# Routed experts in a decoder: gate and up weights issued ahead of down weights, and down weights padded to 128 rows

## The chip, the cores and the metric

The kernel runs on one core of a Trainium2 chip. The metric is the device time of one execution in microseconds (us). A core has five engines with instruction streams of their own: TensorE (PE: matmuls; PEld: their weight loads), VectorE (DVE), ScalarE (ACT), GpSimd (POOL) and SyncE (SP), which here issues most of the DMAs. They meet at semaphores only. DMAs issued by SyncE and by GpSimd stand in two queues and are carried out by the same 16 DMA engines.

## What is computed

Two decoder layers over x of 4 x 256 tokens of 256 numbers: attention, cross attention and a feed-forward part in each, with a layer norm after every part. The change touches the first feed-forward part, a sparse layer of 64 experts of which each token takes 6:

```python
topk_w, topk_ids = _grouped_topk(x @ gate_w, bias)
# a token's row goes to slot `pos` of each of its experts, CAP = 48 slots an expert
buf = zeros((E, CAP + 1, H)).at[se, slot].set(x[tok])[:, :CAP]
h = silu(einsum('ech,ehf->ecf', buf, w_gate)) * einsum('ech,ehf->ecf', buf, w_up)   # H = 256, F = 96
out = einsum('ecf,efh->ech', h, w_down)
y = segment_sum(out[se, pos] * valid * w, tok)
shared = silu(x @ ws_gate) * (x @ ws_up) @ ws_down
return y + shared
```

All numbers are float32.

## The kernel before

`build` runs six stages one after the other; each has a block with one hand-written program for each engine, and what stands in a program is run in that order. `routed_experts` is the stage of the change. It takes the 64 experts in 16 groups of four and in 8 blocks of two groups.

Weights: the gate and up weights of a group are one load of 128 rows x 1536 numbers (`load_gate_up`), its down weights one load of 96 rows x 1024 numbers (`load_down`; 96 is F, the dimension summed over in the down product). Both have a ring of `M_RING` = 8 slots in SBUF, so group g uses the slot of group g - 8. Groups 0 to 3 are loaded by `prefetch` in the first stage, the down weights of 4 to 7 in the second, the gate and up weights of 4 to 7 in `routed_experts` ahead of the loop. For groups 8 to 15 SyncE goes through them in turn: it waits until TensorE has done the gate and up matmuls of group g - 8 (semaphore `hidden`), issues the gate and up load, waits until the tail products of that group's block are done (`tails_done`, which counts blocks), and issues the down load.

GpSimd gathers a block's token rows with three indirect DMAs of 128 rows of 256 numbers (`gather(b)`, from `x_rows` into the tile `rows`, L1294), and after the products writes them back with three indirect DMAs (`scatter(b)`, into `placed` in DRAM, L1304). Its order is gather(0), (1), (2), then gather(b + 3) ahead of scatter(b - 1).

TensorE goes through steps i: the `turn` of a block's gathered rows on even i (L931, L934; it waits for that block's gathers), `hidden_of(i - 1)` (gate and up matmuls of one group, L948), `turn_product(i - 2)` (L959), `down(i - 3)` (the down product of the first 32 slots of each expert, L971), and on even i from 4 on `down_tails` of block (i - 4) / 2 (the other 16 slots, L980). ScalarE copies the products out (L1059, L1062). When all 24 scatters have landed SyncE loads the placed rows back (L854), TensorE and VectorE sum them by token, and the layer norm follows; the next stage starts from its result.

Of the kernel before, what the change touches and what calls it, by code (L numbers as in the profile page):

```python
# [26 lines left out]
P = 128  # L27
BATCH, SEQ, DIM, CTX = 4, 256, 256, 64
# [9 lines left out]
M_E, M_K, M_F, M_GROUPS, M_KG, M_SCALE = 64, 6, 96, 8, 4, 2.5  # L38
# [60 lines left out]
class Env:  # L99

    def __init__(self, nc, ctx, at):
        self.nc, self.at = nc, at
        self.x = ctx.enter_context(nc.sbuf_tensor("x", [P, TILES, DIM], F32))
        self.xT = ctx.enter_context(nc.sbuf_tensor("xT", [P, KC, TOKENS], F32))
        self.const = ctx.enter_context(nc.sbuf_tensor("const", [P, sum(n for _, n in at.values())], F32))
# [20 lines left out]
def tools(nc, ctx, tag):  # L127

    own = []

    def clear():
        nc.clear_and_free_semaphores(own)
        nc.all_engine_barrier()  # L133

    ctx.callback(clear)

    def sb(name, shape, dt=F32):
        return ctx.enter_context(nc.sbuf_tensor(f"{tag}_{name}", shape, dt))

    def ps(name, shape, dt=F32):  # L140
        return ctx.enter_context(nc.psum_tensor(f"{tag}_{name}", shape, dt))

    def sem(name):
        own.append(nc.alloc_semaphore(f"{tag}_{name}"))
        return own[-1]
    return sb, ps, sem
# [572 lines left out]
M_Q, M_GROUPS4, M_RING = 4, 16, 8  # L719
M_HEAD, M_TAIL = 32, M_CAP - 32  # L720
# [10 lines left out]
class Experts:  # L731
# [3 lines left out]
    def __init__(self, nc, ctx, a, x_rows, placed):  # L735
        sb, _, sem = tools(nc, ctx, "mw")
        self.a, self.x_rows, self.placed = a, x_rows, placed
        self.w_gu = sb("gu", [P, M_RING, M_Q, 2, KC * M_F])
        self.w_d = sb("d", [M_F, M_RING, M_Q, DIM])
        self.rows = sb("rows", [P, M_TILES, DIM])  # L740
        self.wr, self.bias = sb("wr", [P, KC, M_E]), sb("bias", [P, M_E])
        self.wsg, self.wsu, self.wsd = sb("wsg", [P, KC, M_F]), sb("wsu", [P, KC, M_F]), sb("wsd", [M_F, DIM])
        self.router_loaded, self.shared_loaded, self.cleared, self.filled, self.kept = (
            sem(n) for n in ("router_loaded", "shared_loaded", "cleared", "filled", "kept"))
        held, late = self.rows[:].rearrange("p n c -> p (n c)"), self.w_gu[:, M_EARLY:M_RING, :, :, :].rearrange("p r q u f -> p (r q u f)")
        self.pair_w = [held[:, W_SIZE * n:W_SIZE * n + W_SIZE] for n in range(3)] + [late[:, W_SIZE * n:W_SIZE * n + W_SIZE] for n in range(3)]
        self.pairs_loaded = sem("pairs_loaded")
        self.k_cos, self.k_sin, self.kT = (late[:, TOKENS * n:TOKENS * n + TOKENS] for n in range(3))
        self.gu_loaded, self.d_loaded = ([sem(f"{n}{s}") for s in range(M_RING)] for n in ("gu_loaded", "d_loaded"))
# [27 lines left out]
def routed_experts(nc, env, ew, first, lf, latent_w, pairs):  # L777
# [5 lines left out]
    G, GE, NG = M_GROUPS, M_E // M_GROUPS, M_GROUPS4  # L783
    A, B = slice(0, M_CAP), slice(M_PAD, M_PAIR)
    with ExitStack() as ctx:
        sb, ps, sem = tools(nc, ctx, "me")
# [18 lines left out]
        headT, tailT = sb("headT", [M_F, 2, 4, M_HEAD]), sb("tailT", [M_F, 2, 2, 2, 4 * M_TAIL])  # L805
        op, hp, tp, ht = ps("op", [P, 2, 512]), ps("hp", [P, 2, 512]), ps("tp", [P, 2, 512]), ps("ht", [P, 2, 512])
# [5 lines left out]
        x_turned, xs_copied, hidden, silu_done, prod_done, prod_turned, prod_copied, heads_done, tails_done, heads_kept, tails_kept = (  # L812
            sem(n) for n in ("x_turned", "xs_copied", "hidden", "silu_done", "prod_done", "prod_turned", "prod_copied", "heads_done", "tails_done", "heads_kept", "tails_kept"))
# [19 lines left out]
        with nc.Block() as block:  # L833
            @block.sync
            def _(sp):
                sp.dma_start(lf.area[:], latent_w[OTHERS]).then_inc(last_loaded, 16)
                for n in range(OTHERS):
                    sp.wait_ge(pw_kept, n + 1)
                    sp.dma_start(pairs[n + 1], pw[n % 2]).then_inc(pw_stored[n % 2], 16)
                    if 3 <= n < OTHERS - 1:  # L840
                        for g in FREED[n - 3]:
                            ew.load_gate_up(sp, g)
                for g in range(M_RING, NG):
                    sp.wait_ge(hidden, g - M_RING + 1)
                    ew.load_gate_up(sp, g)
                    sp.wait_ge(tails_done, (g - M_RING) // 2 + 1)
                    ew.load_down(sp, g)
                sp.wait_ge(scattered, 16 * M_TILES)
                for t in range(TILES):
                    r = t % M_GOT  # L850
                    if t >= M_GOT:
                        sp.wait_ge(summed, t - M_GOT + 1)
                        sp.wait_ge(own_added, (M_K - PR) * (t - M_GOT + 1))
                    sp.dma_start(got[:, M_K * DIM * r:M_K * DIM * (r + 1)], ew.placed[P * t:P * t + P, 0:M_K * DIM]).then_inc(got_loaded[r], 16)  # L854
                first.prefetch(sp)

            @block.tensor
            def _(pe):
                pe.wait_ge(ew.router_loaded, 32)
                for t in range(TILES):  # L860
                    for k in range(KC):
                        mm = pe.matmul(op[:, 0, M_E * t:M_E * t + M_E], env.xT[:, k, P * t:P * t + P], ew.wr[:, k, :], start=(k == 0), stop=(k == KC - 1))
                mm.then_inc(routed, 1)
                pe.wait_ge(ew.shared_loaded, 48)
                for w, bank, s in ((ew.wsg, tp, gate_done), (ew.wsu, ht, up_done)):
                    for c in range(2):
                        for k in range(KC):
                            mm = pe.matmul(bank[0:M_F, c, :], w[:, k, :], env.xT[:, k, 512 * c:512 * c + 512], start=(k == 0), stop=(k == KC - 1))
# [37 lines left out]
                for t in range(TILES):  # L906
                    mm = pe.matmul(hp[M_E * (t // 4):M_E * (t // 4) + M_E, 0, P * (t % 4):P * (t % 4) + P], key[:, t, :], env.c("ident"), start=True, stop=True)
# [54 lines left out]
                def down(g):  # L962
                    s, h = g % M_RING, g % 2
                    pe.wait_ge(prod_copied, 2 * g + 2)
                    pe.wait_ge(ew.d_loaded[s], 16 * (g // M_RING) + 16)
                    if g == 0:
                        pe.wait_ge(put_ready, 1)
                    else:
                        pe.wait_ge(heads_kept, g)
                    for e in range(4):  # L970
                        mm = pe.matmul(op[M_HEAD * e:M_HEAD * e + M_HEAD, 0, DIM * h:DIM * h + DIM], headT[:, h, e, :], ew.w_d[:, s, e, :], start=True, stop=True)  # L971
                    mm.then_inc(heads_done, 1)

                def down_tails(b):
                    if b:
                        pe.wait_ge(tails_kept, b)
                    for e in range(2):
                        for at in range(4):
                            s, h = (2 * b + at // 2) % M_RING, at // 2
                            mm = pe.matmul(op[M_HEAD * at:M_HEAD * at + M_HEAD, 1, 0:DIM], tailT[:, b % 2, h, at % 2, M_HEAD * e:M_HEAD * e + M_HEAD],  # L980
                                           ew.w_d[:, s, 2 * (at % 2) + e, :], start=(e == 0), stop=(e == 1))
                    mm.then_inc(tails_done, 1)

                for i in range(NG + 3):
                    if i < NG and i % 2 == 0:
                        turn(i // 2)
                    if 1 <= i < NG + 1:
                        hidden_of(i - 1)
                    if 2 <= i < NG + 2:
                        turn_product(i - 2)  # L990
                    if i >= 3:
                        down(i - 3)
                        if i % 2 == 0:
                            down_tails((i - 4) // 2)
# [2433 lines left out]
def four_experts(w):  # L3428

    return w.reshape(M_GROUPS4, M_Q, w.shape[1], w.shape[2]).transpose(0, 2, 1, 3)  # L3430
# [31 lines left out]
```

## Time and profile before

| | |
|---|---|
| median of 3 runs | 1396.19 us (1394.39 to 1396.74) |
| profiled execution | 1395.58 us, of which the span of the trace is 1393.7 |
| TensorE matmuls busy | 1262.3 us, 91% of the span |
| VectorE, ScalarE, GpSimd busy | 813.6, 547.9 and 521.7 us |
| moved by DMA | 106.57 MB, 76 GB/s over the span |
| gate and up loads | 16, of 768 KB each (786 thousand bytes), median 14.7 us from issue to landing |
| down loads | 16, of 384 KB each (393 thousand bytes), median 11.8 us |

The shares are means over six stages with different limits. In the stage of the change the gate and up matmuls run from 354.0 to 412 us of the span, and SyncE starts to load the placed rows back at 421.5.

### The profile page before, as it was taken

How to read it: one execution, taken by the hardware profiler on the slowest of the kernel's cores; microseconds unless marked ns; L12 is line 12 of the kernel's file. 1: busy time of each engine (PE TensorE's matmuls, PEld its weight loads, DVE VectorE, ACT ScalarE, POOL GpSimd, SP SyncE). 2: the span in 40 equal slices, each digit the busy share in tenths (PEclk: the TensorE clock that was granted, in tenths of full speed). 3: DMA queues.
4: the chain of work that ended last, by engine and by line, in shares of the span. 5: the costliest groups of instructions: out<-in, count | busy, mean ns of one | idle time of the engine just before them, and what ended most of it. 6: DMA issues, size and time to landing. Idle time of an engine off the chain costs nothing. (4 is left out here: it accounts for less than half of the span.)

```text
span 1393.7 us, 25099 instructions
## 1 busy us (share of the span) xinstructions
PE 1262.3 (91%) x9172; PEld 835.1 (60%) x9172; DVE 813.6 (58%) x1828; ACT 547.9 (39%) x1273; POOL 521.7 (37%) x595
## 2 busy tenths in 40 slices
PE   7999999948876787999999977799999989899998
PEld 4868778735545444676777766355555555344487
DVE  5474655557435565776767423587777774733253
ACT  4554647134122666667666331134344352000010
POOL 3453626541751467467577201322222201600010
PEclk9999999959898798999999977899999999999999
DMA  3010029445776202122121110100000206642100
GB/s 133 24 38 15 23 82 306 169 162 225 219 202 198 80 12 34 33 39 41 25 42 23 24 39 1 65 18 22 21 22 29 65 1 178 189 128 72 31 8 23
DMA packets 144167, 106.57 MB, mean 76 GB/s; under 512 B 87872, under 2 KB 130088, under 8 KB 142912
## 3 DMA queue, kind: packets, MB, share of 16 engines
q1 hardware_dynamic: 135904, 88.31, 22.2%
q0 software_dynamic: 4496, 13.33, 3.4%
q10 hardware_dynamic: 3664, 3.55, 0.8%
q8 instruction: 66, 1.08, 0.3%
q14 instruction: 37, 0.30, 0.1%
HBM read 84.16 MB, written 22.35 MB: 76 GB/s over the span
## 5 line engine op out<-in xcount | busy, mean ns | idle before, releaser
L2833 PE MATMUL la_banks<-la_xe,la_f_w 128*128 128x512 f32 x348 | 151.4, 593 | 3.6 <-DVE la_xe L3211 3.6
L2192 DVE SCALAR_TENSOR_TENSOR dh_front<-dh_pj,df_conv,dh_front 128x510 f32<-128x510 f32 x144 | 107.4, 746 | 77.0 <-ACT dh_front L1931 73.3
L3374 POOL TENSOR_TENSOR la_area<-la_area 128x512 f32<-128x512 f32 x48 | 60.3, 1278 | 172.3 <-DVE la_area L3054 151.9
L2833 PEld LDWEIGHTS la_banks<-la_xe,la_f_w 128*128 128x128 f32 x348 | 65.6, 191 | 83.5 <-issue 83.4
L346 POOL TENSOR_TENSOR wa_qkT<-lf_area 128x512 f32<-128x512 f32 x40 | 50.8, 1269 | 97.2 <-DVE lf_area L318 97.2
L3211 DVE TENSOR_TENSOR la_xe<-xT,la_area 128x1024 f32<-128x1024 f32 x29 | 52.6, 1831 | 55.2 <-PE la_banks L2833 48.1
L2951 ACT ACTIVATE la_area<-la_banks,la_nmax 128x256 f32<-128x256 f32 x128 | 58.9, 474 | 58.6 <-DVE la_nmax L3063 58.6
L350 POOL TENSOR_TENSOR mw_gu<-mw_gu,const 128x384 f32<-128x384 f32 x64 | 63.7, 1000 | 29.9 <-ACT mw_gu L381 29.9
L3394 POOL TENSOR_TENSOR la_o_rstd<-la_o_var,la_minus_half 128x1 f32<-128x1 f32 x8 | 6.4, 803 | 164.3 <-DVE la_o_var L3273 164.3
L2959 ACT COPY la_area<-la_banks 128x512 f32<-128x512 f32 x64 | 37.5, 589 | 56.3 <-PE la_banks L2682 56.0
L273 PE MATMUL wa_po<-wa_wo,mw_rows 128*128 128x256 f32 x256 | 56.6, 380 | 0.0
L2886 PE MATMUL la_banks<-la_y,la_area 128*128 128x256 f32 x256 | 56.2, 380 | 0.0
L3063 DVE TENSOR_REDUCE la_nmax<-la_banks 128x4 f32<-128x1024 f32 x32 | 39.1, 1222 | 26.9 <-PE la_banks L2668 26.6
L1645 PE MATMUL dh_pj<-xT,df_w 128*128 128x512 f32 x96 | 50.2, 649 | 3.4 <-PEq L133 3.4
L2886 PEld LDWEIGHTS la_banks<-la_y,la_area 128*128 128x128 f32 x256 | 48.6, 191 | 6.7 <-issue 0.5
L273 PEld LDWEIGHTS wa_po<-wa_wo,mw_rows 128*128 128x128 f32 x256 | 48.2, 191 | 6.1
L3074 DVE TENSOR_SCALAR la_area<-la_area,la_rec 128x256 f32<-128x256 f32 x128 | 50.2, 454 | 1.1
L318 DVE TENSOR_TENSOR lf_area<-wa_swap,const 128x512 f32<-128x512 f32 x40 | 48.1, 1203 | 0.0
L1645 PE MATMUL dh_pj<-xT,dh_w 128*128 128x512 f32 x96 | 47.7, 622 | 0.0
L2635 PE MATMUL la_banks<-xT,lf_area 128*128 128x512 f32 x96 | 45.4, 616 | 2.5 <-PEq L133 2.5
L2635 PE MATMUL la_banks<-xT,la_area 128*128 128x512 f32 x96 | 44.8, 602 | 0.0
L1294 POOL DMA_INDIRECT mw_rows<-x_rows,me_take x24 | 26.3, 1097 | 47.3 <-issue 45.6
(621 smaller groups left out, 3071.7 us busy)
## 6 DMA issues: line engine op xcount, KB each, us to landing
mw_gu<-in_L_ffn_gate_up SPq DMA_DIRECT2D x16, 768.0 KB, 14.7
placed<-mw_rows SPq DMA_DIRECT2D x8, 768.0 KB, 10.6
mw_d<-in_L_ffn_down SPq DMA_DIRECT2D x16, 384.0 KB, 11.8
mw_rows<-placed SPq DMA_DIRECT2D x8, 768.0 KB, 6.3
la_area<-w_table POOLq DMA_DIRECT2D x6, 1024.0 KB, 12.1
pairs<-me_picked SPq DMA_DIRECT2D x7, 704.0 KB, 3.9
la_f_w<-in_L_ffn_q_proj SPq DMA_DIRECT2D x32, 128.0 KB, 2.2
la_f_w<-in_L_ffn_k_proj SPq DMA_DIRECT2D x32, 128.0 KB, 2.4
```

Source lines behind the costliest of these rows:

```text
L273: mm = pe.matmul(po[:, (t + 1) % 2, 0:DIM], encT[:, i, P * t:P * t + P], wos[:, i, :], start=(i == 0), stop=(i == A_G - 1))
L346: pool.tensor_tensor(qkT[:, m, 512 * c:512 * c + 512], t_cos[:, n % 2, :], t_sin[:, n % 2, :], ALU.add).then_inc(rotated, 1)
L350: pool.tensor_tensor(masked[:, u % 3, :], probs[:, u % 2, :], env.c("a_mask"), ALU.mult).then_inc(mask_done, 1)
L1645: mm = pe.matmul(pj[:, n % 2, :], w[a % 2][:, m, k, :], env.xT[:, k, 512 * s:512 * s + 512], start=(k == 0), stop=(k == KC - 1))
L2192: dve.scalar_tensor_tensor(dst, src[:, :, 0:SEQ - j], conv[:, a, m, D_CONV - 1 - j:D_CONV - j], dst, ALU.mult, ALU.add).then_inc(tapped, 1)
L2635: mm = pe.matmul(qb[:, n, :], wabs[i % 2][:, k, n, :], env.xT[:, k, 512 * c:512 * c + 512], start=(k == 0), stop=(k == KC - 1))
L2833: mm = pe.matmul(acc[c][m], f_w[n % SLOTS][:, m, k, :], xe[(n - U) % RING][:, k, :], start=first and k == 0, stop=last and k == KC - 1)
L2886: mm = pe.matmul(o_acc[t % 4], ae[t % RING][:, x, :], f_wo[:, x, :], start=(x == 0), stop=(x == F_E - 1))
L2951: ins = act.activation(e[:, u % 2, a, n, :], sc[bank(j, b)][:, a, n, :], ACT.Exp, bias=nmax[:, a, t:t + 1], accum_out=total[:, a, t:t + 1])
L3074: ins = dve.tensor_scalar(en[:, u % 2, a, n, :], e[:, u % 2, a, n, :], rec[:, a, 2 * b + n:2 * b + n + 1], None, ALU.mult)
L3211: dve.tensor_tensor(xe[(n - U) % RING][:], env.xT[:, :, HALF * c:HALF * c + HALF], wb[c][:, x:x + 1, :].to_broadcast([P, KC, HALF]), ALU.m ...
L3374: pool.tensor_tensor(qrot[:, c, n, :], prod[:, c, 2 * n, :], prod[:, c, 2 * n + 1, :], ALU.add).then_inc(rotated, 1)
```

## The change

Three things. The tile of the down weights, `w_d`, gets 128 partitions instead of 96, and the array in DRAM that it is loaded from is padded by 32 rows of zeros a group; every down load so moves 128 rows. The matmuls read rows 0 to 95 as before. And in SyncE's program the gate and up loads of groups 8 to 15 are issued up to three groups ahead of the down loads, with the down loads of a block's two groups together behind one wait for that block's tails.

```diff
-        self.w_d = sb("d", [M_F, M_RING, M_Q, DIM])
+        self.w_d = sb("d", [P, M_RING, M_Q, DIM])
...
-                for g in range(M_RING, NG):
-                    sp.wait_ge(hidden, g - M_RING + 1)
-                    ew.load_gate_up(sp, g)
+                def next_gate_up(g):
+                    if g < NG:
+                        sp.wait_ge(hidden, g - M_RING + 1)
+                        ew.load_gate_up(sp, g)
+
+                for g in range(M_RING, M_RING + 2):
+                    next_gate_up(g)
+                for g in range(M_RING, NG, 2):
+                    next_gate_up(g + 2)
+                    next_gate_up(g + 3)
                     sp.wait_ge(tails_done, (g - M_RING) // 2 + 1)
                     ew.load_down(sp, g)
+                    ew.load_down(sp, g + 1)
...
-                        mm = pe.matmul(op[M_HEAD * e:M_HEAD * e + M_HEAD, 0, DIM * h:DIM * h + DIM], headT[:, h, e, :], ew.w_d[:, s, e, :], start=True, stop=True)
+                        mm = pe.matmul(op[M_HEAD * e:M_HEAD * e + M_HEAD, 0, DIM * h:DIM * h + DIM], headT[:, h, e, :], ew.w_d[0:M_F, s, e, :], start=True, stop=True)
...
-                                           ew.w_d[:, s, 2 * (at % 2) + e, :], start=(e == 0), stop=(e == 1))
+                                           ew.w_d[0:M_F, s, 2 * (at % 2) + e, :], start=(e == 0), stop=(e == 1))
...
-        "L0_ffn_down": four_experts(given.pop("L0_ffn_w_down")).reshape(M_GROUPS4, M_F, -1),
+        "L0_ffn_down": np.pad(four_experts(given.pop("L0_ffn_w_down")).reshape(M_GROUPS4, M_F, -1), ((0, 0), (0, P - M_F), (0, 0))),
```

On SyncE, in the loop of the routed experts, the program of before has this order for groups 8 to 10 (`mw_gu` are gate and up weights, `mw_d` down weights; a semaphore stands under the name of its first user: `wa_k_rot` is `hidden`, `xc_shift_done` is `tails_done`):

```order
L753 DMA mw_gu<-in_L_ffn_gate_up 128x1536 [waits wa_k_rot]
L757 DMA mw_d<-in_L_ffn_down 96x1024 [waits xc_shift_done]
L753 DMA mw_gu<-in_L_ffn_gate_up 128x1536 [waits wa_k_rot]
L757 DMA mw_d<-in_L_ffn_down 96x1024 [waits xc_shift_done]
L753 DMA mw_gu<-in_L_ffn_gate_up 128x1536 [waits wa_k_rot]
```

It goes on so to group 15. The whole loop of the changed program, groups 8 to 15, in the same place:

```order
L753 DMA mw_gu<-in_L_ffn_gate_up 128x1536 [waits wa_k_rot] x4
L757 DMA mw_d<-in_L_ffn_down 128x1024 [waits xc_shift_done]
L757 DMA mw_d<-in_L_ffn_down 128x1024
L753 DMA mw_gu<-in_L_ffn_gate_up 128x1536 [waits wa_k_rot] x2
L757 DMA mw_d<-in_L_ffn_down 128x1024 [waits xc_shift_done]
L757 DMA mw_d<-in_L_ffn_down 128x1024
L753 DMA mw_gu<-in_L_ffn_gate_up 128x1536 [waits wa_k_rot] x2
L757 DMA mw_d<-in_L_ffn_down 128x1024 [waits xc_shift_done]
L757 DMA mw_d<-in_L_ffn_down 128x1024
L757 DMA mw_d<-in_L_ffn_down 128x1024 [waits xc_shift_done]
L757 DMA mw_d<-in_L_ffn_down 128x1024
```

Four gate and up loads (groups 8 to 11) now stand ahead of the first down load, where it was one; after that two gate and up loads alternate with two down loads that share one wait; and the last four loads are all down loads.

## Rows read from the trace of the kernel before

**Rows 1.** Waits of SyncE's queue, 340 to 440: total us, times, longest

```profile
SPq L854 <- DMA placed<-mw_rows,me_put: 33.7, 1, 33.7
```

**Rows 2.** Waits of TensorE from 353 to 419: total us, times, longest

```profile
PE me_tp L931 <- DMA mw_rows<-x_rows,me_take: 6.1, 2, 3.7
```

**Rows 3.** Timeline of the stage: start, length, engine, line, [idle before, releaser]

```profile
358.19 2.17 PE L948 MATMUL me_hp<-mw_gu,lf_area 128*48 128x192 f32 x16
...
376.76 1.51 PE L948 MATMUL me_hp<-mw_gu,lf_area 128*48 128x192 f32 x16
...
391.20 0.75 PE L931 MATMUL me_tp<-const,mw_rows 128*128 128x128 f32 x4 [2.39 <-DMA mw_rows<-x_rows,me_take]
...
395.31 1.51 PE L948 MATMUL me_hp<-mw_gu,lf_area 128*48 128x192 f32 x16
...
401.43 1.13 PE L931 MATMUL me_tp<-const,mw_rows 128*128 128x128 f32 x4 [3.71 <-DMA mw_rows<-x_rows,me_take]
...
408.18 1.51 PE L948 MATMUL me_hp<-mw_gu,lf_area 128*48 128x192 f32 x16
...
421.50 15.89 SPq L854 DMA_DIRECT2D mw_rows<-placed  x8
```

**Rows 4.** Windows: busy us by engine, then granted clock, DMA share, GB/s

```profile
388.80:391.20 2.40, 0.01 (x3) 0.00 (x1) 0.86 (x4) 0.37 (x1) 1.96 (x2) 1.00 1.00 271
...
401.40:408.20 6.80, 6.78 (x50) 3.77 (x50) 2.36 (x7) 0.70 (x2) 0.29 (x1) 0.56 0.74 224
```

**Rows 5.** Gathers issued in four windows: count, starts, us to landing (min/median/max)

```profile
L1294 POOL DMA_INDIRECT mw_rows<-x_rows,me_take x4: 998/1008/1297, 342.7 to 346.9; - x4
DMA to landing us min/median/max: 4.9/6.3/7.1
L1294 POOL DMA_INDIRECT mw_rows<-x_rows,me_take x3: 997/998/998, 354.7 to 357.3; - x3
DMA to landing us min/median/max: 3.0/5.5/6.0
...
L1294 POOL DMA_INDIRECT mw_rows<-x_rows,me_take x3: 1011/1527/1705, 379.2 to 382.6; - x3
DMA to landing us min/median/max: 8.3/8.6/8.6
L1294 POOL DMA_INDIRECT mw_rows<-x_rows,me_take x3: 1002/1011/1045, 388.9 to 391.6; - x3
DMA to landing us min/median/max: 8.4/8.5/9.8
```

**Rows 6.** Windows with different DMA traffic; the last two columns are share and GB/s

```profile
225.00:240.00 15.00, 15.00 (x119) 14.49 (x118) 5.96 (x20) 12.65 (x25) 9.57 (x11) 1.00 1.01 250
...
270.00:276.00 6.00, 6.00 (x36) 4.74 (x33) 4.44 (x19) 0.52 (x1) 1.01 (x1) 1.00 1.01 421
...
340.00:345.00 5.00, 3.22 (x23) 2.52 (x22) 3.76 (x13) 1.80 (x5) 2.02 (x2) 1.00 1.00 415
368.00:405.00 37.00, 30.90 (x334) 18.64 (x332) 16.95 (x55) 7.81 (x22) 26.67 (x24) 0.94 1.01 288
...
363.00:368.00 5.00, 5.00 (x63) 3.32 (x62) 3.44 (x12) 1.45 (x4) 1.79 (x3) 1.00 0.18 57
```

**Rows 7.** Down loads that SyncE issues from 386 to 388: starts, us to landing

```profile
L757 SPq DMA_DIRECT2D mw_d<-in_L_ffn_down x2: 328/379/430, 386.5 to 387.4; - x2
...
DMA to landing us min/median/max: 18.2/19.9/21.5
```

**Rows 8.** Timeline of GpSimd's last scatters: start, length, [idle before, releaser]

```profile
400.70 0.99 POOL L1304 DMA_INDIRECT placed<-mw_rows,me_put  x1 [0.30 <-issue]
408.48 0.98 POOL L1304 DMA_INDIRECT placed<-mw_rows,me_put  x1 [6.79 <-ACT mw_rows L1059]
...
414.12 0.98 POOL L1304 DMA_INDIRECT placed<-mw_rows,me_put  x1 [1.35 <-ACT mw_rows L1059]
...
419.27 0.98 POOL L1304 DMA_INDIRECT placed<-mw_rows,me_put  x1 [0.31 <-issue]
```

## The prediction

> **What bounds the kernel now.** The page's chain of waits reaches back only to the last third of the span, so the routed experts' stage, which the change touches, has to be judged from its own stretch. First the waits of SyncE: it sits for 33.7 us until the last scatter into `placed` has landed [rows 1], and only then issues the loads of the rows to be summed, at 421.50 [rows 3]. All that follows is made from these sums, so I take a microsecond of the stage for a microsecond of the kernel.
>
> Next, TensorE's own waits in the stage. The largest line is the turn of the gathered rows (`turn`, L931), 6.1 us in two waits, released by the gather DMA [rows 2]; no line of it waits for a weight load. The timeline places them: 2.39 us before the turn of block 6 at 391.20 and 3.71 us before that of block 7 at 401.43 [rows 3]. The windows add the price of the second: the granted clock stays at 1.00 (2.4 GHz) through the idle 388.8 to 391.2, but has 0.56 on average (mostly the lower level of 1.2 GHz) from 401.4 to 408.2 [rows 4]. The same program step, from a turn to the gate and up matmuls two groups on, takes 408.18 - 401.43 = 6.75 us there and 395.31 - 391.20 = 4.11 us after the turn of block 6 [rows 3]: 2.64 us lost to the clock.
>
> Why are gathers late? GpSimd issues them in time; they take long to land. Gathers of 354.7 to 357.4 land in 3.0 to 6.0 us, those of block 6 in 8.3 to 8.6, those of block 7 in 8.4, 8.5 and 9.8 [rows 5]. The last one, issued at 391.6, lands at 401.4, which is when TensorE starts again. Beside them runs SyncE's queue of expert weights: the DMA engines' share is 1.01 from 368 to 405 at 288 GB/s, and only 0.18 in the five microseconds ahead of it [rows 6]. The final down load, issued at 387.4, takes 21.5 us and lands at 408.9 [rows 7].
>
> **The rate is what stands out.** From 270 to 276, with 128-row loads alone, the engines move 421 GB/s, and from 340 to 345, with 128-row gate and up loads, stores and gathers, 415. From 225 to 240, where gate/up loads alternate with 96-row down loads and nothing else of weight runs, it is 250, at the same full share [rows 6]. So a queue with the 96-row loads in it runs at some 60% of what the others reach, without any gather beside it.
>
 Padding alone would then gain nothing, where [rows 6] show 250 for a mix of which two thirds are gate/up, so these are slowed as well; the rows decide.
>
> **The change, part by part.** *Padding.* A gate/up load is 128 x 1536 x 4 bytes = 786 KB; a down load grows from 393 to 524 KB. The eight prefetched down loads are issued in the two stages ahead and are used only in this one: free, with what lies between as cover; without that cover a load's third more would cost a few tenths of a microsecond each. In the loop, SyncE's work after gate/up 8 is 7 x 786 + 8 x 524 = 9.70 MB, before 8.65.
>
> *Order.* Gate/up 9 is freed when TensorE has done group 1, at 358.19 + 2.17 = 360.4, not at 367.6 behind down 8; gate/up 15 when group 7 is done, 376.76 + 1.51 = 378.3 [rows 3], not at 386.9. So the nearly idle 363 to 368 is filled, and the last four down loads alone are issued late. SyncE's new waits for `hidden` hold nothing up: in TensorE's order group 2b+3 comes before the tails of block b, so the `tails_done` wait behind them is still the later one.
>
> *When the queue empties.* GpSimd adds some 131 KB each 1.5 us, 85 GB/s. At 415 GB/s in all, SyncE has 330 and 9.70 MB take 29 us: from 363 to 392. At today's 288 it has 203: 48 us, to 411. The nearest row to a stream of 128-row loads beside gathers is 340 to 345, but half of that are stores and gathers are few, so I put the end some way behind 392, about when the last gathers are issued.
>
> *Are down loads then late?* Down 8 and 9 now queue behind gate/up 9 to 11. Even at 203 GB/s that is 3.4 MB, 17 us, done by 380; group 8's product is TensorE's last work before the idle at 388.8. Down 10 and 11 land by 393 at that rate, needed just before the idle at 397.7. No price.
>
> *Gathers.* Call L the time to landing of block 7's last gather. Bounds: 3.0, the best row, and 9.8, today's. Beside 128-row traffic it was 4.9 to 7.1 (342 to 347) and 3.0 to 6.0 (354 to 358) [rows 5]. I take 5.5, the median of the second row, since the queue is about to run dry: landing at 391.6 + 5.5 = 397.1 and a turn 4.3 us earlier. For block 6, in mid-stream, I take 6.3, the median of the first: 382.6 + 6.3 = 388.9, when TensorE has just come free. It then needs 6.5 us (391.20 to 401.43 - 3.71 = 397.7) to the turn of block 7: 395.4, and waits 1.7 us. An idle of 2.39 left the clock up, so the 2.64 us of low clock go too.
>
> *Limit.* GpSimd scatters at intervals of 1.29 us. After 400.70 eight are left; back to back the last would start at 411.02 instead of 419.27 [rows 8], so nothing over 8.25 us can come out. The one at 414.12 waits for ScalarE's copy; it stands fourth, 405.86 in that chain, so TensorE's gain passes through in full up to 8.26.
>
> **Sum:** 4.3 + 2.6 = 6.9 us. The profiled execution took 1395.58; 1395.58 - 6.9 = 1388.7. The median of the runs is 0.6 above that execution, so 1389.3. By the bounds: L = 3.0 gives TensorE's own limit, a turn at 395.3, 6.1 + 2.6 = 8.7, cut to 8.25 by GpSimd: 1387.9. L = 9.8 gives nothing: 1396.2.
>
> **Rivals.** *The wait stays.* Today's L of blocks 6 and 7 is flat, 8.3 to 9.8, while the queue behind grows, so it seems to depend on there being a load beside the gather, not on how many. If gathers keep the pace down to some 290 GB/s, the queue is full until 411 and L stays 8.5: a turn at 400.1, 1.3 us gained, 1394.9, or nothing. For it: blocks 6 and 7 in [rows 5]. Against: the 415 GB/s beside gathers. The Trainium skill (DMA: Bandwidth & Descriptors, Queues, rings and completion order) has each DMA engine go round its queues packet by packet, which is this rival's mechanism; the flat latency agrees.
>
> *Half way.* The queue empties near 399 (355 GB/s). L is about 7.5, the turn comes at 399.1, and as block 6's wait is gone TensorE idles 3.7 us, as long as the idle that dropped the clock: 2.3 us, 1393.9.
>
> *Slower.* The padded rows keep the present rate, a packet in front of each gather is a third longer, and L grows. It decides from 2.8 us on, 0.2% of 1396 and about what a measurement of this kernel can tell from no change: L above 12.6. At 13 the time is 1399.4. For it speaks only that 9.8 already stands above 8.5; against it that no gather in [rows 5] is near 12.
>
> *The change does nothing because weights never were waited for:* true of [rows 2], but the gathers share the engines; it is the first rival in other words.
>
> **How the numbers follow.** Full gain 0.60, the wait stays 0.22, half way 0.13, slower 0.05. Faster by over 0.2%: the first and most of the third, 0.70; within: 0.25; slower: 0.05. The likeliest is 1389.3. The range begins at 1387.0, GpSimd's limit less a microsecond of spread (the three runs lie 2.4 apart), and ends at 1395.2, which takes in the half way case and that part of the first rival that gains its 1.3 us; some 0.12 of that rival and the slower case stay outside.
>
> **What the changed profile would show.** If right: the DMA share high already from 361, over 350 GB/s from 368 to 390, the last down load landed before 396; gathers of block 7 landing in under 7 us; no wait at the turn of block 6 and under 2.4 us at block 7; granted clock 1.00 from 363 until the products end; the last scatter some 7 us earlier. Wrong in the rate if it stays near 290 GB/s; wrong in the latency if the queue empties early and gathers still need 8 us; wrong in the clock if a wait under 2.4 us is followed by 0.5; wrong in the passing-on if the loads behind the last scatter start earlier and the end does not. A weight load named as what TensorE waits for would say that the new order starves the down products.

## The result and the profile after

The changed kernel takes 1393.08 us (median of 19 runs, 1389.57 to 1397.18), the kernel before 1396.74 in the same comparison (19 runs). The ratio is 0.997 [0.996, 0.998]: 3.7 us faster, inside the predicted range, and about half of the predicted 6.9. A second comparison of the same two kernels (after_2 below, 6 runs) gives 0.9958 [0.9945, 0.9972], 5.9 us by the ratio. By the two intervals the gain is 2.8 to 5.6 and 3.9 to 7.7 us. The profiled execution took 1394.12 us, with a span of 1392.1.

The page's first lines, of the changed kernel:

```profile
span 1392.1 us, 25099 instructions
PE 1269.8 (91%) x9172; PEld 839.1 (60%) x9172; DVE 813.2 (58%) x1828; ACT 547.8 (39%) x1273; POOL 521.7 (37%) x595
```

The same 9172 matmuls, yet TensorE is busy 7.5 us longer than before (1262.3), while the span is 1.6 us shorter. Waits have gone, and part of the time has come back as busy time. The trace shows both the gain in the stage and a first loss behind it.

**The stage first.** TensorE's and SyncE's waits in it (total us, times, longest), answering to [rows 1, 2]:

```profile
PE me_tp L939 <- DMA mw_rows<-x_rows,me_take: 9.5, 2, 9.2
SPq L862 <- DMA placed<-mw_rows,me_put: 25.9, 1, 25.9
```

The 9.2 us are the wait for the stage's first gathers, which the kernel before has too (8.51; 8.6 to 9.4 in the other profiles) and which lay ahead of the stretch of [rows 2]. What remains of the two waits there is 0.26 us. SyncE's last wait falls from 33.7 to 25.9. The windows, answering to [rows 6] (TensorE, its weight loads, VectorE, ScalarE, GpSimd; then granted clock, DMA share, GB/s):

```profile
228.00:236.00 8.00, 8.00 (x64) 7.74 (x63) 3.33 (x11) 6.67 (x14) 5.32 (x6) 1.00 1.01 411
363.00:368.00 5.00, 5.00 (x52) 3.20 (x50) 3.12 (x11) 1.02 (x4) 3.46 (x4) 1.00 0.95 309
368.00:380.00 12.00, 12.00 (x142) 7.26 (x142) 7.27 (x25) 3.44 (x10) 8.20 (x7) 1.00 1.00 391
380.00:390.00 10.00, 10.00 (x124) 5.96 (x122) 5.17 (x18) 2.85 (x8) 7.99 (x7) 1.00 1.03 406
395.00:400.00 5.00, 4.99 (x61) 3.05 (x55) 3.05 (x10) 1.37 (x4) 3.78 (x5) 1.00 0.30 100
```

The share is full as before, but at 391 to 406 GB/s instead of 288, 363 to 368 is no longer idle, and by 395 the queue has run dry. The last two down loads (SyncE's queue, from 389 on) show it too, against 21.5 us in [rows 7]:

```profile
L757 SPq DMA_DIRECT2D mw_d<-in_L_ffn_down x2: 328/380/432, 389.0 to 389.4; - x2
...
DMA to landing us min/median/max: 5.7/6.3/7.0
```

TensorE's timeline, answering to [rows 3] (start, length, [idle before, releaser]):

```profile
391.54 0.75 PE L939 MATMUL me_tp<-const,mw_rows 128*128 128x128 f32 x4 [0.26 <-DMA mw_rows<-x_rows,me_take]
...
398.07 0.74 PE L939 MATMUL me_tp<-const,mw_rows 128*128 128x128 f32 x4
...
402.18 1.51 PE L956 MATMUL me_hp<-mw_gu,lf_area 128*48 128x192 f32 x16
```

The turn of block 7 waits for nothing. From it to the gate and up matmuls two groups on it is 402.18 - 398.07 = 4.11 us, where [rows 3] have 6.75: the 2.64 us of low clock are gone, and the granted clock is 1.00 until 412. GpSimd's last scatters, answering to [rows 8], and SyncE's loads:

```profile
408.31 0.98 POOL L1312 DMA_INDIRECT placed<-mw_rows,me_put  x1 [0.30 <-ACT mw_rows L1070]
...
413.47 0.98 POOL L1312 DMA_INDIRECT placed<-mw_rows,me_put  x1 [0.30 <-issue]
...
415.71 12.61 SPq L862 DMA_DIRECT2D mw_rows<-placed  x7
```

No scatter waits longer than the 0.30 us that lie between any two. GpSimd's own issue chain now ends the stage. From the first gather to SyncE's first load the stage takes 415.71 - 344.76 = 70.95 us; in [rows 3, 5] it took 421.50 - 342.67 = 78.83.

**Then what lies behind it.** TensorE, from the last turn of x to the first projections of the next stage; before:

```profile
449.68 1.74 PE L1014 MATMUL me_op<-const,x 128*128 128x128 f32 x8 [3.06 <-DVE x L1260]
454.85 3.75 PE L1645 MATMUL dh_pj<-xT,df_w 128*128 128x512 f32 x4 [3.44 <-PEq L133]
458.40 3.75 PE L1548 MATMUL dh_bd<-df_wab,xT 128*128 128x24 f32 x32
461.98 3.66 PE L1645 MATMUL dh_pj<-xT,df_w 128*128 128x512 f32 x4
...
472.78 1.88 PE L1645 MATMUL dh_pj<-xT,df_w 128*128 128x512 f32 x4
```

And after:

```profile
443.35 2.30 PE L1022 MATMUL me_op<-const,x 128*128 128x128 f32 x8 [3.06 <-DVE x L1268]
448.52 3.75 PE L1653 MATMUL dh_pj<-xT,df_w 128*128 128x512 f32 x4 [2.87 <-PEq L133]
452.07 6.86 PE L1556 MATMUL dh_bd<-df_wab,xT 128*128 128x24 f32 x32
458.76 3.76 PE L1653 MATMUL dh_pj<-xT,df_w 128*128 128x512 f32 x4
...
470.53 1.88 PE L1653 MATMUL dh_pj<-xT,df_w 128*128 128x512 f32 x4
```

Read down the starts: 6.33 us ahead at the turn of x and at the first projection, 3.22 ahead at the second, 2.25 at the last row. One group of 32 small matmuls takes 6.86 us instead of 3.75. The windows of 20 us from the turn of x name the cause, before (first row) and after (second; the third column from the end is the clock):

```profile
449.60:469.60 20.00, 16.48 (x58) 9.43 (x59) 10.46 (x29) 8.48 (x14) 4.43 (x9) 0.74 0.39 126
```

```profile
443.30:463.30 20.00, 17.08 (x50) 11.60 (x51) 7.55 (x21) 5.31 (x9) 2.89 (x7) 0.51 0.39 126
```

A mean clock of 0.74 is 10 us at the lower level (1.2 GHz); 0.51 is nearly all of the 20. Before, the clock comes back ahead of the 32 matmuls, to fall once more for 3.4 us at 462; after, it stays down through them without a break.

### The profile page after: what moved, and what is told of

Same layout as the page of the kernel before. It is cut to its first block and busy times, and to the rows that moved or that the text cites. A ratio compares the mean times of both kernels' runs of the same rounds, so it can differ in the third digit from the quotient of the medians.

```text
span 1392.1 us, 25099 instructions
## 1 busy us (share of the span) xinstructions
PE 1269.8 (91%) x9172; PEld 839.1 (60%) x9172; DVE 813.2 (58%) x1828; ACT 547.8 (39%) x1273; POOL 521.7 (37%) x595
## 5 line engine op out<-in xcount | busy, mean ns | idle before, releaser
L1302 POOL DMA_INDIRECT mw_rows<-x_rows,me_take x24 | 26.3, 1096 | 48.0 <-issue 45.4
## 6 DMA issues: line engine op xcount, KB each, us to landing
placed<-mw_rows SPq DMA_DIRECT2D x8, 768.0 KB, 10.2
```

## The experiments

A stage below is the time from its first gather to SyncE's first load of placed rows, "behind" the rest of the span. Single spans scatter by about 3 us either way and the first gather comes at 342 to 346 us whatever the kernel, so each is good for a stretch, not for a total; totals are the medians and ratios. Low-clock lengths are added up from windows of 1 us (each counts twice the share by which its granted clock is under 1.00).

| kernel | median us (runs) | ratio to before | stage us | behind us |
|---|---|---|---|---|
| before_2 | 1397.03 (10) | 0.9994 [0.9976, 1.0012] | 76.38 | 974.5 |
| order_only | 1396.10 (11) | 0.9979 [0.9963, 0.9995] | 75.53 | 974.9 |
| pad_only | 1395.37 (12) | 0.9972 [0.9956, 0.9987] | 73.48 | 972.8 |
| after_2 | 1393.24 (6) | 0.9958 [0.9945, 0.9972] | 70.83 | 979.9 |
| after_delay | 1393.68 (12) | 0.9963 [0.9948, 0.9977] | 73.18 | 973.6 |
| after_no_picks | 1391.99 (10) | 0.9952 [0.9937, 0.9967] | 68.83 | 975.7 |
| before_warm | 1398.93 (12) | 0.9999 [0.9983, 1.0016] | 76.70 | 976.1 |
| after_warm | 1395.47 (12) | 0.9976 [0.9957, 0.9994] | 70.74 | 979.1 |
| before_warm_9 | 1392.67 (12) | 0.9972 [0.9957, 0.9986] | 77.47 | 970.7 |
| after_warm_10 | 1385.27 (6) | 0.9924 [0.9906, 0.9941] | 70.87 | 966.2 |
| after_112 | 1395.78 (10) | 0.9997 [0.9980, 1.0014] | 76.52 | 973.8 |

The first four rows share one set of runs of the kernel before (median 1398.72), the next four another (1398.75), the last three a third (1396.38).

### Both kernels once more, and each part alone

before_2 and after_2 are the two kernels unchanged, for a second profile of each. pad_only has only the padded tile and array, with the old order of loads (the array's line and the matmuls' are as in the change):

```diff
-        self.w_d = sb("d", [M_F, M_RING, M_Q, DIM])
+        self.w_d = sb("d", [P, M_RING, M_Q, DIM])
...
```

order_only has only SyncE's new loop, with 96-row loads:

```diff
...
+                    next_gate_up(g + 2)
+                    next_gate_up(g + 3)
                     sp.wait_ge(tails_done, (g - M_RING) // 2 + 1)
                     ew.load_down(sp, g)
+                    ew.load_down(sp, g + 1)
```

> The kernel of before, unchanged, to have a second profile. Theory A (what the low clock costs elsewhere in the program is chance, run by run): its low-clock time differs from the first profile's 159 us by 10 us or more, and the places of the low stretches behind the expert stage differ by several microseconds. Theory B (the program decides it): within some 5 us of 159 in all, with the same stretches. Time equal to before within 0.2% either way.

> The changed kernel, unchanged, for a second profile and more times. The first profile has the expert stage 7.9 us shorter (first gather to loads of the placed rows) but the span only 1.6 us shorter, with 176 us of low clock against 159, among them 20.4 us from 443 on against 10.2 at the like place. Theory A (chance): the stage is again 7 to 8.5 us shorter, but the low stretch behind it is now nearer 10 us. Theory B (the program decides): again about 20 us of low clock behind the stage and 170 or more in all. Ratio to before 0.996 to 0.998 either way.

> Only the padding: down loads of 128 rows, SyncE's order as before. If the rate is the cause (96-row loads slow the shared queue), the DMA rate from 368 on rises from 288 to 350 or more GB/s, block 7's last gather lands within 7 us, both waits of TensorE before turns shrink under 1 us and the stage (first gather to loads of the placed rows) takes 71 to 73 us against 78.8: nearly all of the change's gain. If the order is the cause (filling the idle 363 to 368), the stage stays within 1.5 us of 78.8.

> Only the order: gate and up loads ahead, down loads of 96 rows. If the rate is the cause: the rate stays 260 to 300 GB/s, the queue runs to about 405 of the first profile's time, block 7's gathers still need 8 us or more, and the stage is 77 to 79 us. If the order is the cause: the stage falls to 71 to 74 us with gathers landing in under 7 us.

The repeats first. before_2 shows a stage of 76.38, not 78.83: its two idles are 2.16 and 2.35 us, and the clock falls for 3.4 us behind them instead of 6.8. So [rows 3, 4] show the long end of what the kernel before does. Up to 1378 us the low clock adds up to 153.6 us in the first profile of the kernel before, 163.8 in before_2 and 170.7 in both of the changed kernel. Two profiles of one kernel can thus lie 10 us apart, as chance (theory A) asks for, while the stretches just behind the stage are the same in both (10.2 us from 451 and from 448). after_2 repeats 70.95 within 0.12 us, and shows what the first profile lacked, block 7's gathers (their landing answers to [rows 5]):

```profile
L1302 POOL DMA_INDIRECT mw_rows<-x_rows,me_take x3: 999/1012/1053, 391.5 to 394.2; - x3
...
DMA to landing us min/median/max: 3.5/3.9/4.3
```

Median 3.9 us instead of 8.5. The gain of the stage is therefore 5.5 (the repeats) to 7.9 us (the first profiles).

Of it the padding alone makes 2.9 to 5.4 us (its stage was expected at 71 to 73, with both waits under 1 us) and the order alone 0.9 to 3.3, hardly more than the 2.45 us by which the two stages of the kernel before differ. The full rate is the padding's. From 228 to 236, where SyncE works off the prefetched loads and neither gathers nor the new loop run, order_only and pad_only show:

```profile
228.00:236.00 8.00, 8.00 (x65) 7.74 (x64) 3.22 (x11) 6.67 (x14) 5.42 (x6) 1.00 1.03 277
```

```profile
228.00:236.00 8.00, 8.00 (x64) 7.75 (x63) 3.33 (x11) 6.67 (x14) 5.32 (x6) 1.00 1.02 414
```

The kernel before has 257 there. The order adds some rate of its own in the loop, where several gate and up loads now follow each other: order_only moves 330 GB/s from 368 to 390, against 277 to 292 before and 386 to 406 with both parts. In pad_only the late start of the gate and up loads still makes block 7 wait 2.89 us (gathers land in 6.8 to 6.9); in order_only blocks 6 and 7 wait 1.83 and 1.80 us. Only the two together leave no wait. By the ratios both alone are faster than before, by 0.2 to 0.3%, and each by less than the two together (0.42%), though the intervals overlap.

### Is it the bytes or the number of rows

after_112 is the changed kernel with 112 rows in the down loads in place of 128:

```diff
-        self.w_d = sb("d", [P, M_RING, M_Q, DIM])
+        self.w_d = sb("d", [112, M_RING, M_Q, DIM])
...
-        "L0_ffn_down": np.pad(four_experts(given.pop("L0_ffn_w_down")).reshape(M_GROUPS4, M_F, -1), ((0, 0), (0, P - M_F), (0, 0))),
+        "L0_ffn_down": np.pad(four_experts(given.pop("L0_ffn_w_down")).reshape(M_GROUPS4, M_F, -1), ((0, 0), (0, 112 - M_F), (0, 0))),
```

> The changed kernel with down weights in 112 rows instead of 128. Computes the same. If what is fast is a load of exactly 128 rows: the prefetch stretch of eight loads alone (228 to 236, 411 GB/s with 128 rows, 253 with 96) runs at 250 to 300 GB/s, and the stage takes 74 to 77 us. If the rate goes with the share of rows used: some 330 GB/s and a stage of 72 to 73. If any row count above 96 were as good: 400 and 71.

```profile
228.00:236.00 8.00, 8.00 (x65) 7.74 (x64) 2.98 (x10) 6.89 (x14) 5.46 (x6) 1.00 1.03 254
```

254 GB/s, as slow as with 96 rows. Block 7's gathers land in 7.7 to 8.0 us, TensorE waits 1.12 and 2.97 us for blocks 6 and 7, the stage is as long as in before_2, and the total is that of before. So the rate in this stretch does not rise in step with the rows: 16 rows fewer than 128 take the whole gain away. The short loads slow the 128-row gate and up loads in the same queue too, which the rate of a mix alone would not show: in the trace of the kernel before, the gate and up load issued at 216.10 lands at 237.85, 2.95 us behind the load ahead of it; in the changed kernel the one issued at 218.28 lands at 235.06, 1.88 us behind. A packet of it (one row, 6144 bytes) takes 397 ns on average there from 226 to 239, and 238 ns from 226 to 235 in the changed kernel. In the loop, with the new order, after_112 moves 330 to 338 GB/s from 368 to 390, like order_only. Not told apart is whether the row count in SBUF decides or the size and place of a group's block in DRAM: the two change together in these edits.

### Does a microsecond of the stage pass on

The profiles suggested that what is lost behind the stage hangs on the moment at which the stage ends, because that sets how long the clock stays down; against it stands that a microsecond of the stage is a microsecond of the kernel. (The expectations name their theories and what each asks for.) after_delay lengthens GpSimd's chain by some memsets of tiles that are no longer needed, ahead of the last scatters:

```diff
+                for spare in (left, resume, scb, cand, crep):
+                    pool.memset(spare[:], 0.0)
                 scatter(M_BLOCKS - 1)
```

after_no_picks goes the other way. VectorE's six operations that pick the weights of the sum, which run beside the gathers, are replaced; the weights of the sum are the constant 1 there:

```diff
-                        along(dve.scalar_tensor_tensor(picked[:, n - 2, :, :], count[:], float(n - 1), wsel[:], ALU.is_equal, ALU.mult))
+                        along(dve.memset(picked[:, n - 2, :, :], 1.0))
```

> The changed kernel with five idle GpSimd memsets (some 2.6 us) ahead of the last block's scatters, so that the stage ends where that of the padding-only kernel did (73.5 us). Computes the same. Theory B (what is lost behind the stage hangs on when the stage ends): the low-clock stretch that began at 443 and lasted 20.4 us falls to about 10, so that the delay costs nothing: 1392 to 1394, same as the changed kernel or faster. Theory A (chance, or a loss that has nothing to do with the clock): the delay shows in full, 2.6 us slower than the changed kernel, 1395.5 to 1396.5.

> The changed kernel with VectorE's six scalar_tensor_tensor products that pick the weights by rank (two SBUF inputs each) replaced by memsets of ones: the weights of the sum are wrong, nothing else is left out. In both traces GpSimd's indirect DMAs take 1.5 to 1.7 us instead of 1.0 where one of these six runs beside them. If GpSimd's issue is what ends the stage now: all its gathers and scatters take 1.0 us, and the stage falls from 70.9 by 2 to 3.3 us to 67.6 to 69. If TensorE or the DMA queue ends it: within 0.7 us of 70.9.

In after_delay the stage is 2.3 us longer than in the changed kernel, and the total is not measurably different (0.9963 [0.9948, 0.9977] beside 0.9958 and 0.997). The runs alone do not rule out that the delay passes on in full: 2.3 us on top of 0.9958 would be 0.9974, inside that interval. In the profile those 2.3 us are made good at once. TensorE of after_delay, in the same place as above, and its 20 us from the turn of x:

```profile
447.87 3.44 PE L1655 MATMUL dh_pj<-xT,df_w 128*128 128x512 f32 x4 [3.19 <-PEq L133]
451.14 4.00 PE L1558 MATMUL dh_bd<-df_wab,xT 128*128 128x24 f32 x32
```

```profile
442.60:462.60 20.00, 16.71 (x59) 9.82 (x60) 10.47 (x29) 8.84 (x14) 4.44 (x9) 0.74 0.40 126
```

The 32 matmuls take 4.00 us, and the clock has the same mean of 0.74 as before the change. after_no_picks, with a stage 2.1 us shorter than the changed kernel's, also has the short low stretch (3.83 us for the 32 matmuls). That the delayed end costs nothing in the profile is what the first view (theory B) asks for; that an earlier end always loses more is out, since after_no_picks ends earliest and loses nothing there. The group takes 3.65 to 4.03 us in every other profile and 6.86 in both profiles of the changed kernel. So the end of the stage alone does not say which of the two comes.

### The clock held up behind the stage

If the clock is what eats the gain, holding it up in both kernels should show the stage's whole gain. Into TensorE's waits behind the products go matmuls of a constant tile into PSUM banks that are written afresh later: n1 while it waits for the placed rows, n2 ahead of the last turn of x and n3 behind it.

```diff
+                def busy(bank, n):
+                    for _ in range(n):
+                        pe.matmul(bank, env.c("ident"), env.const[:, 0:512], start=True, stop=True)
+
+                busy(hp[:, 0, :], 10)
...
+                    busy(op[:, 0, :], 3)
                     turn_x(1)
+                    busy(tp[:, 0, :], 2)
```

n1, n2, n3 are 22, 6, 2 in after_warm and 18, 6, 2 in before_warm; 10, 3, 2 in after_warm_10 (shown) and 9, 3, 2 in before_warm_9.

> The changed kernel with 30 matmuls of no use on TensorE: 22 while it waits for the placed rows, 6 ahead of the last turn of x, 2 behind it. Computes the same. Theory B: the two low-clock stretches behind the stage (10 and 20 us) shrink to 10 or less together, the sums and the head of the next stage run at full clock, and the kernel gains 4 to 8 us over the changed one: 1385 to 1389. Theory A: no gain beyond 1.5 us, since what TensorE does there waits for others anyway.

> The kernel of before with 26 such matmuls in the same three places. Computes the same. Theory B: it gains 2 to 5 us over before, less than the changed kernel gains from it, so that changed against before is 6 to 8 us with the clock held in both, which is the stage's own gain. Theory A: it gains as much as the changed kernel does, and the difference stays at 3.7 us.

> The changed kernel with fewer matmuls of no use: 10, 3 and 2 in place of 22, 6 and 2, since each turned out to take 0.87 us, twice what I had reckoned with, and the 22 held the sums up by 10 us. Computes the same. Theory B (the low clock behind the stage swallows part of the gain): the sums start when the rows have landed, no low-clock stretch from 410 to 460, and 5 to 9 us less than the changed kernel: 1385 to 1389. Theory A (the low clock is no cost there): 1393 to 1394, as without them.

> The kernel of before with 9, 3 and 2 such matmuls in the same places. Computes the same. Theory B: it gains too, 3 to 6 us (its low stretches behind the stage are 10 and 10 us, against 10 and 20), and the changed kernel beats it by 5.5 to 8 us, the stage's own gain. Theory A: no gain, and the difference between the two stays near 3.7.

The first pair was mis-sized. I had taken half of the real time for one such matmul: each makes two passes (x44 for 22) and takes 19.15 / 22 = 0.87 us. In after_warm they held the sums back until 427.70, where the load of the placed rows, issued at 413.46, would have let them start near 418. The clock stayed up, and the price ate it: 0.9976. In before_warm the 18 held the sums until 432.94, with the load issued at 421.77, and nothing was gained (0.9999).

```profile
408.27 19.15 PE L1009 MATMUL me_hp<-const 128*128 128x512 f32 x44
```

after_warm_10 fits:

```profile
408.48 8.85 PE L1009 MATMUL me_hp<-const 128*128 128x512 f32 x20
417.17 0.60 PE L1017 MATMUL me_tp<-mw_wsd,me_s_u 96*128 96x256 f32 x2
418.13 1.97 PE L1021 MATMUL me_tp<-mw_rows,lf_area 128*128 128x256 f32 x8 [0.36 <-DMA mw_rows<-placed]
...
446.72 3.65 PE L1564 MATMUL dh_bd<-df_wab,xT 128*128 128x24 f32 x32
```

```profile
410.00:465.00 55.00, 48.65 (x188) 30.49 (x186) 30.25 (x79) 23.26 (x55) 12.55 (x17) 1.00 0.55 176
```

The useless matmuls end as the rows land, the sums wait 0.36 us, and the clock is 1.00 through sums, layer norm and first projections. The version beats both kernels: 1385.27 us, 0.9924. The like edit in the kernel before gives 0.9972. Between the two, which both have their clock up behind the stage, lie 0.48 points, 6.7 us of 1396 (3.5 to 9.9 by the two intervals, taken as independent), and 7.4 us by the medians; the stages differ by 77.47 - 70.87 = 6.6. (before_warm_9 still has a low stretch of 3.4 us at 404, inside the stage.) The edit itself is worth 0.28 points or 3.9 us in the kernel before and 0.9970 - 0.9924 = 0.46 points or 6.4 us in the changed one with the 0.997 of the first comparison, but 0.34 points or 4.7 us with the 0.9958 of after_2. So the changed kernel had 0.8 to 2.5 us more to get back, which these intervals cannot tell from nothing.

## Why the prediction was right and where it was wrong

**The rate: right.** 391 to 406 GB/s from 368 to 390, where over 350 was asked for. That the 96-row loads slow the whole queue was read off [rows 6], and pad_only (414), order_only (277) and after_112 (254) show it in the prefetch stretch, each with one part of the change altered.

**The order: right, with the smaller share.** The idle stretch from 363 is filled (share 0.95), and no down product ever waits for its weights.

**The end of the queue: right.** The last down load was to land before 396; issued at 389.4, with at most 7.0 us to landing, it does so about then (396.4 at the latest).

**The gathers: better than forecast.** L was put at 5.5 us; the repeat shows 3.5 to 4.3, in the lower half of the bounds 3.0 to 9.8. The queue ran dry while they were under way: they were issued from 391.5 to 394.2, and the DMA share is full until 395 and about half from 395 to 397. Block 6 waits 0.26 us (forecast none) and block 7 not at all (forecast 1.7). The rival in which a gather's latency is flat as long as anything stands in the other queue is not settled by them, as they landed just when the loads ended. pad_only and after_112, where loads ran on, have 6.8 and 7.8 us. For block 6, in mid-stream, 6.3 was taken; after_no_picks shows 6.6 to 6.8.

**The clock in the stage: right.** 1.00 from 363 to the end of the products. The 2.64 us taken from the first profile were its long end, though: before_2 loses less there. The premise that an idle of 2.39 us leaves the clock up and one of 3.71 drops it does not hold in the other profiles: the clock falls to 0.50 behind 2.35 us in before_2 and behind 1.80 in order_only, and stays at 1.00 behind 2.89 in pad_only. In the changed kernel no such wait is left, so the premise was not needed.

**GpSimd's limit: right, and reached.** The scatters are back to back from 395 on. The limit of 8.25 took GpSimd's time ahead of 400.70 as given; with shorter issues there more comes out, as after_no_picks shows (a stage of 68.83). By the stage the forecast of 6.9 stands between the measured 5.5 and 7.9.

**The step that does not hold as written is the passing-on:** "All that follows is made from these sums, so I take a microsecond of the stage for a microsecond of the kernel." The dependence is real, but the time that the next stretch takes is not fixed. In both profiles of the changed kernel TensorE runs the next stage's head at the lower clock for 20 us without a break; in the other profiles without useless matmuls it does so for 10 us, in two pieces. Counted from the first gather, so that the start of the stage drops out, VectorE's first operation on those projections comes 5.3 us earlier than before in the first pair of profiles and 3.05 in the repeats, where the projection ahead of it had been 8.4 and 6.2 earlier: about 3.1 us given back, in each pair. These rows are VectorE's, after and before:

```profile
458.97 0.26 DVE L2117 TENSOR_TENSOR dh_z<-dh_bd,df_dt_b 128x96 f32<-128x96 f32 x1 [3.62 <-PE dh_bd L1556]
```

```profile
462.19 0.26 DVE L2109 TENSOR_TENSOR dh_z<-dh_bd,df_dt_b 128x96 f32<-128x96 f32 x1 [0.52 <-PE dh_bd L1548]
```

These 3.1 us are not yet the loss of the whole execution, because the low stretches differ further on as well. The next one, near 481, is 3.4 us long after and 6.8 before. VectorE's first operation behind a wait of 3.90 us near 705 shows what is left by then; before and after:

```profile
706.57 2.31 DVE L2192 SCALAR_TENSOR_TENSOR dh_front<-dh_pj,df_conv,dh_front 128x510 f32<-128x510 f32 x3 [3.90 <-ACT dh_front L1931]
```

```profile
701.98 2.31 DVE L2200 SCALAR_TENSOR_TENSOR dh_front<-dh_pj,df_conv,dh_front 128x510 f32<-128x510 f32 x3 [3.90 <-ACT dh_front L1939]
```

Counted from the first gather, the changed kernel is 6.68 us ahead here, and 3.07 in the repeats (702.62 against 703.56). The two profiles of the kernel before are themselves 3.21 us apart at this row. At the ends of the spans 3.7 and 0.2 us are left, and the two of the kernel before are 0.1 apart; what changes in between are low stretches at some 780 to 880 us, far behind the change. So no single pair tells how much of the stage's gain reaches the end, and that 6.9 less 3.1 comes near the measured 3.7 is luck.

The prediction had named this way to be wrong ("if the loads behind the last scatter start earlier and the end does not"), but gave it no rival and no price, though the low clock around 451 to 465 stood in the trace of before.

**How firm this is.** That 3.1 us are lost between the first projection and dh_z, at the lower clock, is shown in both pairs of profiles. That this is why the total falls short of 6.9 is not shown, and how far it falls short is open too: the stage gains 5.5 to 7.9 us, the total 2.8 to 5.6 by the first comparison and 3.9 to 7.7 by the second. The pair with the clock held differs by 6.7 us, with 3.5 to 9.9 as its interval, which also takes in 3.7. Nor is it shown that every execution of the changed kernel has the long stretch. It would add 10 us of low clock, less the 3.4 to 6.8 us that the stage no longer has; over 1392 us that lowers the mean granted clock by an estimated 0.001 to 0.002. The 25 executions of the changed kernel have a mean of 0.940, the three sets of the kernel before 0.9392, 0.9396 and 0.9405, which shows no such fall; the two profiled executions of the changed kernel have 0.938 each. Stages both shorter and longer than the changed kernel's leave the short low stretch. What decides whether the clock comes back after 10 us or after 20 stays open.

## What to carry to other kernels

Look at the GB/s at full DMA share, not at the share: a queue can be full at 60% of the rate because of some loads in it, and padding these to 128 rows may pay although more bytes move. A shorter stage passes on only what the next stretches do not lose again; follow the gain row by row past the stage's end, with the granted clock beside it, and compare two profiles of the same kernel before a difference of a few microseconds is given a cause. And once idle time in front of a dense stretch can't be removed, useless matmuls inside a wait that ends later anyway can be worth as much as the change itself (here 4.7 to 6.4 us), if they end before what is waited for lands.

## What the runs showed of the hardware

- From 228 to 236, where gate and up loads of 128 rows alternate with down loads, the queue moves 254 to 277 GB/s at full share with down loads of 96 or 112 rows and 411 to 414 with 128 (before, order_only, after_112; changed kernel, pad_only). The packets of the 128-row loads are slowed as well, 397 ns against 238. Why 128 is needed was not found.
- After idles of about 3 us behind the stage the lower clock lasted about 10 us, in two pieces, in the profiles without useless matmuls, and 20 us in one piece in both of the changed kernel, with almost the same instructions.
- A VectorE operation on two SBUF inputs lengthens GpSimd's issue of an indirect DMA: such operations of 0.68 us start at 381.81 and 385.01 in the changed kernel, beside these gathers, which take their row numbers from an SBUF tile. First the changed kernel's gathers of block 6, then those of after_no_picks, where that operation is a memset:

```profile
381.71 1.71 POOL L1302 DMA_INDIRECT mw_rows<-x_rows,me_take  x1 [0.30 <-issue]
...
385.04 1.53 POOL L1302 DMA_INDIRECT mw_rows<-x_rows,me_take  x1 [0.30 <-issue]
```

```profile
378.05 1.05 POOL L1302 DMA_INDIRECT mw_rows<-x_rows,me_take  x1 [0.30 <-issue]
...
380.72 1.00 POOL L1302 DMA_INDIRECT mw_rows<-x_rows,me_take  x1 [0.30 <-ACT mw_rows L1070]
```

Over the stage's 24 gathers and 24 scatters the mean falls from 1096 to 1045 and from 1043 to 992 ns, 2.4 us in all, and with GpSimd as the limit the stage is 2.1 us shorter. The Trainium skill (SBUF — State Buffer, Who interferes with whom) says that a VectorE instruction with two SBUF inputs contends with a GpSimd instruction that reads SBUF; the trace agrees, with 1.5 to 1.7 us against 1.0.
